# The first attention's loop with another order of work on PE and ScalarE, and block ends without Pool's drain

## The chip, the cores and the metric

The kernel is a Bass program, written by hand, for one core of a Trainium2 chip. The metric is the device time of one execution in microseconds (us). TensorE is called PE, VectorE DVE, ScalarE ACT, GpSimd Pool or POOL, SyncE SP.

## The reference

The reference is two layers of a transformer over x of shape (2, 512, 512): in each layer attention a, a feed-forward part, attention b, and the feed-forward part again, each added to x behind a layernorm. The change touches the order of work in the first attention and the end of all blocks. The first attention has 32 heads over a latent of 4 numbers a token:

```python
C_q = x @ Wq_d + bq_d
C_kv = x @ Wkv_d + bkv_d
q = (C_q @ W_qk + b_qk).reshape(b, s, NUM_HEADS, KV_LAT)
scores = jnp.einsum('bqhd,bkd->bhqk', q, C_kv) / jnp.sqrt(jnp.asarray(KV_LAT, x.dtype))
attn = jax.nn.softmax(scores, axis=-1)
V = (C_kv @ Wv_u + bv_u).reshape(b, s, NUM_HEADS, HEAD_DIM)
out = jnp.einsum('bhqk,bkhd->bqhd', attn, V).reshape(b, s, NUM_HEADS * HEAD_DIM)
return out @ Wo + bo
```

## The kernel before, in words

The program is a row of ten blocks: load, layernorm, attn0a (the first attention), ffn0_after_a, attn0b, ffn0_after_b, attn1a, ffn1_after_a, attn1b, ffn1_after_b. x stays in SBUF as 8 tiles of 128 tokens. In a block each engine runs its own list of instructions, in order, and they meet by semaphores that the program waits on explicitly. At the end of a block every engine drains and all meet at a barrier (the trace puts these instructions at the line of the block's `with ExitStack()`: L249, L1649, L2856 and so on). Behind it `Names.release` (L68) clears the block's semaphores on Pool (L70, which also puts a drain on Pool) and calls a second barrier of all engines (L71), which has a drain on every engine, Pool's too. Pool issues DMAs through its software queue in ffn0, attn0b and attn1b.

`attn0a_block` (L1309) works in 16 steps: one step is a turn of 4 heads (G) for one of the 2 batches. A step has 8 rounds, g = 0 to 7. Scores are computed twice. `scores(step, g)` (L1547) computes them by query, for a quarter of the queries and two heads, with two matmuls of 32 rows into one of two double banks; DVE's `maximum` (L1471) takes the negated maximum over the keys of it. `turn_maxima` (L1543) turns a step's maxima with four transposes, DVE's `shift` adds them to the queries (as one more row of the latent). `scores_by_key(step, u)` (L1560) computes the scores again by key, with one matmul of 32 rows for each of 16 units u, into one of two banks; ACT's `exponential` (L1420) empties it. `times_v` (L1571) multiplies four units with the values, four times a step (8 matmul records each). `project_queries` (L1534, by `mm3` at L37 to L39) makes the next step's queries with three matmuls of 13 rows; ACT's `signed_queries` and DVE's `mix_queries` finish them. `back_to_tokens` (L1583) turns the output, which ACT's `output` has copied, for DVE's `to_tokens`. Projection, turned maxima and turned outputs share one bank, `aux`, in the fixed order of the list `fills`.

The order is written out by hand as one loop over steps and rounds for each engine. It is a pipeline: in the rounds of step s, PE computes the scores by query of s, the scores by key of s - 1, the value products of s - 1 and s - 2, and turns the output of s - 2. PE's order in a round (L1594 to L1613): the scores by query of this round, a pair of scores by key, and then the fills of that round: in g = 0 `turn_maxima` and a value product, in g = 2 a value product and `project_queries`, in g = 4 a value product, in g = 5 `back_to_tokens`, in g = 6 a value product. The partitions decide the row groups of PE: the scores by query take the groups 2a and 2a + 1 with a = g % 2, a unit by key takes group j = u % 4:

```python
rows = slice(GROUP * (2 * a + e), GROUP * (2 * a + e + 1))    # scores, e = 0, 1
rows = slice(GROUP * j, GROUP * (j + 1))                      # scores_by_key, u = 2g - 2 and 2g - 1
```

`scores` of a round waits for the maximum two rounds before, `scores_by_key` of a unit for the exponential two units before.

Of the kernel before, what the change touches and what calls it, by code (L numbers as in the profile page):

```python
# [73 lines left out]
def load_block(nc, m, d):  # L74
# [3 lines left out]
    with ExitStack() as ctx:  # L78
# [5 lines left out]
        loaded, s_starts, s_gate, s_eps = [n.sem(k) for k in ("loaded", "starts", "gate", "eps")]  # L84
        block = ctx.enter_context(nc.Block())

# [35 lines left out]
def layernorm_block(nc, m, prefix):  # L122

    with ExitStack() as ctx:
# [9 lines left out]
        s_xn, s_turned, s_hi, s_lo = [n.sem(k) for k in ("xn", "turned", "hi", "lo")]  # L134
        block = ctx.enter_context(nc.Block())

# [105 lines left out]
def ffn0_chain(nc, m, d, prefix, project=None):  # L242
# [6 lines left out]
    with ExitStack() as ctx:  # L249
# [20 lines left out]
        else:  # L270
# [9 lines left out]
            n.sem(k) for k in ("load", "ones", "bias", "bias_lo", "bias_parts", "y", "x")]  # L280
        block = ctx.enter_context(nc.Block())
        whole = lambda w: w.rearrange("p k o -> p (k o)")
# [304 lines left out]
def ffn1_chain(nc, m, d, prefix, project=False):  # L587
# [11 lines left out]
    with ExitStack() as ctx:  # L599
# [35 lines left out]
        of_experts = lambda t: (2, 0, 1)[t % 3]  # L635
        block = ctx.enter_context(nc.Block())
        half = lambda x, q: x[:, HALF * q:HALF * (q + 1)]
# [671 lines left out]
def attn0a_block(nc, m, d, prefix):  # L1309
# [3 lines left out]

    QLAT, KVLAT, HD = 12, 4, 16
    ROWS = 3 * KVLAT
    MAX_ROW, GROUP = ROWS, 32
    G, TURNS = 4, HEADS // 4
    STEPS = TURNS * BATCH
    N = BATCH * SEQ  # L1320
    NG, NU = 8, QT * G
# [11 lines left out]
    with ExitStack() as ctx:  # L1333
# [32 lines left out]
        s_pv, s_osb, s_recip, s_out = [n.sem(k) for k in ("pv", "osb", "recip", "tokens")]  # L1366
        block = ctx.enter_context(nc.Block())
        LOADS = 6
# [30 lines left out]
        def _(act):  # L1399
# [12 lines left out]
            def signed_queries(step):  # L1412
                act.wait_ge(s_aux, FILL["Q", step])
                if step >= 2:
                    act.wait_ge(s_q, step - 1)
                act.activation(query_part[:, step % 2, :], aux_flat, ACT.Copy, scale=row_kind[:, 2:3])\
                    .then_inc(s_qpart, 1)

            def exponential(step, u):
                kt, j = divmod(u, G)  # L1420
                act.wait_ge(s_by_key, NU * step + u + 1)
                if u == 0 and step >= 2:
                    act.wait_ge(s_pv, QT * (step - 1))
                act.activation(probsT[step % 2][:, kt, j, :, :].rearrange("p t q -> p (t q)"), by_key[u % 2][:, :],  # L1424
                               ACT.Exp).then_inc(s_exp, 1)
# [8 lines left out]
            for step in range(STEPS + 2):  # L1434
                for g in range(NG):
                    if g == 0 and step >= 2:
                        exponential(step - 2, NU - 2)
                        exponential(step - 2, NU - 1)
                    if g >= 1 and 1 <= step <= STEPS:
                        exponential(step - 1, 2 * g - 2)  # L1440
                        exponential(step - 1, 2 * g - 1)
                    if g == 2 and step >= 2:
                        output(step - 2)
                    if g == 3 and step + 1 < STEPS:
                        signed_queries(step + 1)

# [63 lines left out]
        def _(pe):  # L1510
# [81 lines left out]
            pe.wait_ge(s_kmix, 1)  # L1592
            pe.wait_ge(s_ones, 3)
            for step in range(STEPS + 2):  # L1594
                for g in range(NG):
                    if step < STEPS:
                        scores(step, g)
                    if g == 0 and step >= 2:
                        scores_by_key(step - 2, NU - 2)
                        scores_by_key(step - 2, NU - 1)  # L1600
                    if g >= 1 and 1 <= step <= STEPS:
                        scores_by_key(step - 1, 2 * g - 2)
                        scores_by_key(step - 1, 2 * g - 1)
                    if g == 0 and 1 <= step <= STEPS:
                        turn_maxima(step - 1)
                    if g in (0, 2) and step >= 2:
                        times_v(step - 2, 2 + g // 2)
                    if g in (4, 6) and 1 <= step <= STEPS:
                        times_v(step - 1, (g - 4) // 2)
                    if g == 2 and step + 1 < STEPS:  # L1610
                        project_queries(step + 1)
                    if g == 5 and step >= 2:
                        back_to_tokens(step - 2)  # L1613

def attn0b_block(nc, m, d, prefix):
# [32 lines left out]
    with ExitStack() as ctx:  # L1649
# [26 lines left out]
        scores = [n.ps(f"scores{i}", [P, PAIRS, SEQ]) for i in range(2)]  # L1676
# [18 lines left out]
        s_raw = n.sem("raw")  # L1695
        block = ctx.enter_context(nc.Block())

# [528 lines left out]
def attn1a_block(nc, m, d, prefix):  # L2226
# [40 lines left out]
    with ExitStack() as ctx:  # L2267
# [27 lines left out]
        scores = [n.ps(f"scores{i}", [P, PAIRS, SEQ]) for i in range(2)]  # L2295
# [15 lines left out]
        s_copied = [n.sem("copied_first"), n.sem("copied_second")]  # L2311
        block = ctx.enter_context(nc.Block())

# [514 lines left out]
def attn1b_block(nc, m, d, prefix):  # L2828
# [8 lines left out]
    STEPS = TURNS * BATCH  # L2837
# [6 lines left out]
    NG, NU = len(GROUPS), len(BY_KEY)  # L2844
# [11 lines left out]
    with ExitStack() as ctx:  # L2856
# [40 lines left out]
        s_pv, s_osb, s_recip, s_out = [n.sem(k) for k in ("pv", "osb", "recip", "tokens")]  # L2897
        block = ctx.enter_context(nc.Block())
        LOADED = 16 * 4
# [588 lines left out]
```

## Time and profile before

| | us |
|---|---|
| median of 3 runs | 2471.32 |
| lowest and highest | 2469.57, 2484.65 |
| the profiled execution | 2469.07 |
| its span, from the first to the last instruction | 2467.4 |
| PE busy in the span | 2202.6 |
| DVE, ACT, POOL busy | 1448.6, 1121.1, 691.6 |

The profile is of one execution. Times in its rows count from the first instruction. A matmul's end is modelled, so that a busy PE is not PE at its peak; PEld is PE's weight load. "x4 2.27" means four instructions that run together over 2.27 us.
### The profile page before, as it was taken

To read this page: it belongs to the slowest core of one execution; us is meant where nothing else is said; L and a number is where in the kernel's file an instruction comes from. 1 tells how busy PE (TensorE), PEld (TensorE's weight loads), DVE (VectorE), ACT (ScalarE), POOL (GpSimd) and SP (SyncE) were. 2 spreads that over 40 slices of the span, in tenths; PEclk is the share of its full clock that TensorE was granted. 3 is DMA by queue.
4 is the path that set the end of the run, shared out by engine and by line. 5 is a ranking of instruction groups with operands and counts; after the bars stand their busy time and mean duration, and the time that the engine had idled before them with its cause. 6 is when DMAs were issued, how large, how long until landed. Compare 5 with 4: busy or idle time off the path is not lost. (4 is left out here: it accounts for less than half of the span.)

```text
span 2467.4 us, 33960 instructions
## 1 busy us (share of the span) xinstructions
PE 2202.6 (89%) x11760; PEld 1518.8 (62%) x11760; DVE 1448.6 (59%) x2655; ACT 1121.1 (45%) x2710; POOL 691.6 (28%) x871
## 2 busy tenths in 40 slices
PE   4899898878999999999987799999999986899978
PEld 3333356766777777777755666766666764555447
DVE  4787655416665665656645455555555555657746
ACT  2476644214444444444434455545555533325543
POOL 2000000545444444444330111111111121346611
PEclk9699989998999999999999899999999997989989
DMA  2000003661111111111001100000000011443300
GB/s 68 22 1 1 1 22 136 150 146 34 41 46 35 41 46 35 41 39 38 18 35 50 48 32 27 6 32 32 32 32 1 20 48 45 148 98 70 78 22 35
DMA packets 93757, 114.07 MB, mean 46 GB/s; under 512 B 36547, under 2 KB 51267, under 8 KB 91414
## 3 DMA queue, kind: packets, MB, share of 16 engines
q1 hardware_dynamic: 45590, 73.63, 9.2%
q0 software_dynamic: 48000, 38.28, 6.8%
q8 instruction: 98, 1.61, 0.3%
q14 instruction: 69, 0.57, 0.1%
HBM read 84.49 MB, written 27.26 MB: 45 GB/s over the span
## 5 line engine op out<-in xcount | busy, mean ns | idle before, releaser
L1811 POOL TENSOR_TENSOR attn0b_probs<-attn0b_probs,attn0b_recip 128x128 f32<-128x128 f32 (+3 forms) x256 | 192.4, 772 | 223.7 <-DVE attn0b_recip L2050 223.6
L2446 ACT ACTIVATE attn1a_probs<-attn1a_scores,attn1a_negmax 128x128 f32<-128x128 f32 (+3 forms) x256 | 132.6, 523 | 175.5 <-DVE attn1a_negmax L2563 175.5
L1917 ACT ACTIVATE attn0b_probs<-attn0b_scores,attn0b_negmax 128x128 f32<-128x128 f32 (+3 forms) x256 | 132.6, 523 | 150.2 <-DVE attn0b_negmax L2043 149.1
L1477 DVE TENSOR_REDUCE attn0a_negmax<-attn0a_by_query 128x2 f32<-128x1024 f32 x128 | 151.3, 1220 | 37.2 <-PE attn0a_by_query L1556 36.9
L1925 ACT ACTIVATE attn0b_probsT<-attn0b_turned 128x128 f32<-128x128 f32 (+3 forms) x128 | 56.0, 438 | 243.4 <-PE attn0b_turned L2191 242.9
L2204 PE MATMUL attn0b_out<-attn0b_probsT,attn0b_v_now 128*128 128x512 f32 x320 | 153.8, 611 | 10.4 <-DVE attn0b_probsT L2057 10.4
L2376 POOL TENSOR_TENSOR attn1a_q_tok<-attn1a_part_a,attn1a_part_b 128x256 f32<-128x256 f32 x64 | 47.0, 734 | 350.0 <-DVE attn1a_part_b L2588 350.0
L2563 DVE TENSOR_REDUCE attn1a_negmax<-attn1a_scores 128x2 f32<-128x256 f32 (+3 forms) x128 | 105.6, 825 | 52.5 <-PE attn1a_scores L2772 50.6
L2043 DVE TENSOR_REDUCE attn0b_negmax<-attn0b_scores 128x2 f32<-128x256 f32 (+3 forms) x128 | 104.8, 819 | 47.0 <-PE attn0b_scores L2180 46.9
L2784 PE MATMUL attn1a_turned<-ident_f,attn1a_probs 128*128 128x128 f32 x640 | 114.1, 276 | 18.0 <-DVE attn1a_probsT L2571 16.2
L37 PE MATMUL attn0b_aux<-attn0b_wo_hi,attn0b_oT_hi 128*128 128x512 f32 x256 | 125.6, 491 | 1.4 <-DVE attn0b_oT_lo L2061 1.4
L1568 PE MATMUL attn0a_by_key<-attn0a_shifted,attn0a_keys 32*128 32x512 f32 x256 | 105.6, 533 | 18.2 <-ACT probsT_odd L1424 9.5
L2191 PE MATMUL attn0b_turned<-ident_f,attn0b_probs 128*128 128x128 f32 x640 | 95.3, 276 | 22.5 <-POOL attn0b_probs L1811 21.1
L2784 PEld LDWEIGHTS attn1a_turned<-ident_f,attn1a_probs 128*128 128x128 f32 x640 | 76.0, 140 | 56.1 <-ACT attn1a_probs L2446 24.3
L2191 PEld LDWEIGHTS attn0b_turned<-ident_f,attn0b_probs 128*128 128x128 f32 x640 | 75.9, 140 | 47.5 <-POOL attn0b_probs L1811 31.8
L2066 DVE TENSOR_TENSOR x_resident<-x_resident,attn0b_aux 128x512 f32<-128x512 f32 x64 | 44.0, 687 | 103.2 <-PE attn0b_aux L39 103.2
L37 PE MATMUL attn0b_aux<-xnT,attn0b_wq_hi 128*128 128x512 f32 x240 | 101.6, 423 | 2.0 <-ACT attn0b_q_raw L1938 2.0
L2176 PE MATMUL attn0b_scores<-attn0b_kT_hi,attn0b_qT_hi 128*128 128x128 f32 (+3 forms) x256 | 92.2, 360 | 10.6 <-DVE attn0b_qT_lo L2037 10.6
L39 PE MATMUL attn0b_aux<-attn0b_wo_lo,attn0b_oT_hi 128*128 128x512 f32 x256 | 100.6, 393 | 0.0
L38 PE MATMUL attn0b_aux<-attn0b_wo_hi,attn0b_oT_lo 128*128 128x512 f32 x256 | 100.3, 392 | 0.0
L38 PE MATMUL attn0b_aux<-xnT,attn0b_wq_lo 128*128 128x512 f32 x240 | 96.5, 402 | 0.0
L39 PE MATMUL attn0b_aux<-xnT,attn0b_wq_hi 128*128 128x512 f32 x240 | 95.9, 399 | 0.0
(507 smaller groups left out, 6175.2 us busy)
## 6 DMA issues: line engine op xcount, KB each, us to landing
pre<-in_b_o SPq DMA_DIRECT2D x16, 1024.0 KB, 5.6
pre<-in_b_q SPq DMA_DIRECT2D x8, 1024.0 KB, 6.1
pre<-in_b_kv SPq DMA_DIRECT2D x5, 1024.0 KB, 5.6
attn0b_vals<-attn0b_v_out SPq DMA_DIRECT2D x16, 256.0 KB, 4.8
attn0b_keys_hi<-attn0b_part_hi POOLq DMA_DIRECT2D x32, 128.0 KB, 4.8
attn0b_keys_lo<-attn0b_part_lo POOLq DMA_DIRECT2D x32, 128.0 KB, 7.2
attn0b_v_now<-attn0b_vals SPq DMA_DIRECT2D x16, 256.0 KB
attn0b_kT_hi<-attn0b_keys_hi POOLq DMA_DIRECT2D x16, 256.0 KB, 3.1
```

What stands on the lines that cost most here:

```text
L37: pe.matmul(out, lhs[0], rhs[0], start=start, stop=False)
L38: pe.matmul(out, lhs[1], rhs[0], start=False, stop=False)
L39: return pe.matmul(out, lhs[0], rhs[1], start=False, stop=stop)
L1477: dve.tensor_reduce(into, by_query[g % 2][:, :, :], AX.X, ALU.max, negate=True).then_inc(s_max, 1)
L1568: pe.matmul(by_key[u % 2][:, :], keys[rows, bass.ts(b * QT + kt, P)], shifted[rows, step % 2, :], start=True, stop=True).then_inc(s_by_key, 1)
L1811: pool.tensor_tensor(x, x, recip[:, r % 2, e:e + 1].broadcast_to([P, (qt + 1) * P]), ALU.mult).then_inc(s_scaled, 1)
L1917: act.activation(probs[:, r % 2, e, 0:width], scores[r % 2][:, e, 0:width], ACT.Exp, bias=negmax[:, r % 2, e:e + 1], accum_out=sums[:, r % ...
L2191: last = pe.transpose(turned[:, e, k, :], probs[:, r % 2, e, bass.ts(k, P)], m.ident[:, :])
L2204: last = pe.matmul(out[:, :, :].rearrange("v g q -> v (g q)"), v_now[:, b, k, :], probsT[:, at % 2, k, :, :].rearrange("p g q -> p (g q)") ...
L2446: act.activation(probs[:, r % 2, e, 0:width], scores[r % 2][:, e, 0:width], ACT.Exp, bias=negmax[:, r % 2, e:e + 1], accum_out=sums[:, h % ...
L2563: dve.tensor_reduce(negmax[:, r % 2, :], scores[r % 2][:, :, 0:(qt + 1) * P], AX.X, ALU.max, negate=True).then_inc(s_max, 1)
L2784: last = pe.transpose(turned[:, k, :], probs[:, r % 2, e, bass.ts(k, P)], m.ident[:, :])
```

## The change

Three things change. On PE the scores by query move one place ahead: those of round 0 are issued ahead of the loop, and each round issues its pair of scores by key, then the scores by query of the next round, then its fills. `project_queries` moves from round 2 to round 1, and `signed_queries` on ACT from round 3 (behind its exponentials) to round 2, ahead of `output`. And every block of the program (eight places in the code, ten blocks) is opened with `no_gpsimd_drain=True`, by which the drain of Pool at the end of the block is left out; the other engines still drain and all engines meet at a barrier of semaphores. `Names.release` is as it was. DVE's list in attn0a isn't changed.

```diff
-        block = ctx.enter_context(nc.Block())
+        block = ctx.enter_context(nc.Block(no_gpsimd_drain=True))
...
                     if g >= 1 and 1 <= step <= STEPS:
                         exponential(step - 1, 2 * g - 2)
                         exponential(step - 1, 2 * g - 1)
+                    if g == 2 and step + 1 < STEPS:
+                        signed_queries(step + 1)
                     if g == 2 and step >= 2:
                         output(step - 2)
-                    if g == 3 and step + 1 < STEPS:
-                        signed_queries(step + 1)
...
             pe.wait_ge(s_ones, 3)
+            scores(0, 0)
             for step in range(STEPS + 2):
                 for g in range(NG):
-                    if step < STEPS:
-                        scores(step, g)
                     if g == 0 and step >= 2:
                         scores_by_key(step - 2, NU - 2)
                         scores_by_key(step - 2, NU - 1)
                     if g >= 1 and 1 <= step <= STEPS:
                         scores_by_key(step - 1, 2 * g - 2)
                         scores_by_key(step - 1, 2 * g - 1)
+                    after = NG * step + g + 1
+                    if after < NG * STEPS:
+                        scores(after // NG, after % NG)
                     if g == 0 and 1 <= step <= STEPS:
                         turn_maxima(step - 1)
...
-                    if g == 2 and step + 1 < STEPS:
+                    if g == 1 and step + 1 < STEPS:
                         project_queries(step + 1)
```

## Rows read from the trace of the kernel before

**Rows 1.** Stretches: us, busy PE PEld DVE ACT POOL (instructions), PEclk, DMA
```profile
82.00:96.00 14.00, 13.07 (x49) 4.97 (x47) 8.63 (x9) 7.58 (x15) 0.00 (x0) 0.50 0.00 0
...
138.00:152.00 14.00, 12.79 (x80) 5.10 (x78) 11.42 (x13) 9.98 (x20) 0.00 (x0) 1.00 0.00 1
```

**Rows 2.** Waits, 96 to 294 us: who waited for whom, us, times, longest
```profile
DVE attn0a_negmax L1477 <- PE attn0a_by_query L1556: 33.7, 36, 2.2
...
PEld attn0a_by_key L1568 <- ACT attn0a_probsT L1424: 23.5, 47, 1.0
PEld attn0a_by_key L1568 <- ACT probsT_odd L1424: 23.3, 47, 0.9
```

**Rows 3.** Timeline of one step: start, us, engine, line, operation, [idle before]
```profile
143.74 0.50 PE L1556 MATMUL attn0a_by_query<-attn0a_keys,attn0a_queries 32*128 32x512 f32 x2
...
143.82 0.50 PE L1568 MATMUL attn0a_by_key<-attn0a_shifted,attn0a_keys 32*128 32x512 f32 x2
143.90 0.22 PEld L1556 LDWEIGHTS attn0a_by_query<-attn0a_keys,attn0a_queries 32*128 32x128 f32 x2
144.13 0.42 PE L1556 MATMUL attn0a_by_query<-attn0a_keys,attn0a_queries 32*128 32x512 f32 x2
...
144.32 2.27 ACT L1424 ACTIVATE attn0a_probsT<-attn0a_by_key 128x512 f32<-128x512 f32 x4 [1.46 <-PE attn0a_by_key L1568]
...
144.97 0.98 PE L1568 MATMUL attn0a_by_key<-attn0a_shifted,attn0a_keys 32*128 32x512 f32 x2 [0.42 <-ACT attn0a_probsT L1424]
...
145.88 1.06 PE L1577 MATMUL attn0a_out<-probsT_odd,attn0a_values 128*32 128x512 f32 x8
...
146.88 0.49 PE L37 MATMUL attn0a_aux<-attn0a_lat_hi,attn0a_wqk_hi 13*128 13x512 f32 x1
...
147.02 0.60 ACT L1431 ACTIVATE attn0a_o_sb<-attn0a_out 128x512 f32<-128x512 f32 x1 [0.42 <-PE attn0a_out L1577]
...
147.68 0.39 PE L1568 MATMUL attn0a_by_key<-attn0a_shifted,attn0a_keys 32*128 32x512 f32 x1
...
148.76 0.99 PE L1568 MATMUL attn0a_by_key<-attn0a_shifted,attn0a_keys 32*128 32x512 f32 x2 [0.45 <-ACT attn0a_probsT L1424]
...
150.68 0.61 PE L1568 MATMUL attn0a_by_key<-attn0a_shifted,attn0a_keys 32*128 32x512 f32 x2
...
151.89 0.98 PE L1568 MATMUL attn0a_by_key<-attn0a_shifted,attn0a_keys 32*128 32x512 f32 x2
...
153.80 0.50 PE L1568 MATMUL attn0a_by_key<-attn0a_shifted,attn0a_keys 32*128 32x512 f32 x2
...
155.02 0.98 PE L1568 MATMUL attn0a_by_key<-attn0a_shifted,attn0a_keys 32*128 32x512 f32 x2
...
155.93 0.66 PE L1544 MATMUL attn0a_aux<-ident_f,attn0a_negmax 128*128 128x128 f32 x4
...
156.51 1.07 PE L1577 MATMUL attn0a_out<-attn0a_probsT,attn0a_values 128*32 128x512 f32 x8
...
157.58 0.49 PE L1568 MATMUL attn0a_by_key<-attn0a_shifted,attn0a_keys 32*128 32x512 f32 x2
```

**Rows 4.** attn1b's end: count, ns min/median/max, first, last start; next block's row
```profile
L2856 POOLq DRAIN  x1: 11202/11202/11202, 2369.6 to 2369.6; - x1
...
L2856 DVEq DRAIN  x1: 456/456/456, 2372.5 to 2372.5; - x1
...
2381.71 0.34 SPq L642 DMA_DIRECT2D ffn_after_b_bias<-in_ffn_bias  x1
```

**Rows 5.** Other Pool drains: attn0b, both ffn0 blocks, and the release (L70, L71)
```profile
L1649 POOLq DRAIN  x1: 5598/5598/5598, 1288.5 to 1288.5; - x1
...
L249 POOLq DRAIN  x2: 467/1477/2487, 383.5 to 1313.3; - x2
...
L70 POOLq DRAIN  x11: 60/105/133, 11.1 to 2466.9; - x11
...
L71 POOLq DRAIN  x11: 34/34/46, 11.3 to 2467.1; - x11
```

More of the change, by code:

```diff
@@ L134, in layernorm_block @@
         s_xn, s_turned, s_hi, s_lo = [n.sem(k) for k in ("xn", "turned", "hi", "lo")]
-        block = ctx.enter_context(nc.Block())
+        block = ctx.enter_context(nc.Block(no_gpsimd_drain=True))
         @block.vector
@@ L280, in ffn0_chain @@
             n.sem(k) for k in ("load", "ones", "bias", "bias_lo", "bias_parts", "y", "x")]
-        block = ctx.enter_context(nc.Block())
+        block = ctx.enter_context(nc.Block(no_gpsimd_drain=True))
         whole = lambda w: w.rearrange("p k o -> p (k o)")
@@ L635, in ffn1_chain @@
         of_experts = lambda t: (2, 0, 1)[t % 3]
-        block = ctx.enter_context(nc.Block())
+        block = ctx.enter_context(nc.Block(no_gpsimd_drain=True))
         half = lambda x, q: x[:, HALF * q:HALF * (q + 1)]
@@ L1366, in attn0a_block @@
         s_pv, s_osb, s_recip, s_out = [n.sem(k) for k in ("pv", "osb", "recip", "tokens")]
-        block = ctx.enter_context(nc.Block())
+        block = ctx.enter_context(nc.Block(no_gpsimd_drain=True))
         LOADS = 6
@@ L1695, in attn0b_block @@
         s_raw = n.sem("raw")
-        block = ctx.enter_context(nc.Block())
+        block = ctx.enter_context(nc.Block(no_gpsimd_drain=True))
         def query_bank(c):
@@ L2311, in attn1a_block @@
         s_copied = [n.sem("copied_first"), n.sem("copied_second")]
-        block = ctx.enter_context(nc.Block())
+        block = ctx.enter_context(nc.Block(no_gpsimd_drain=True))
         def half(y, heads, h):
@@ L2897, in attn1b_block @@
         s_pv, s_osb, s_recip, s_out = [n.sem(k) for k in ("pv", "osb", "recip", "tokens")]
-        block = ctx.enter_context(nc.Block())
+        block = ctx.enter_context(nc.Block(no_gpsimd_drain=True))
         LOADED = 16 * 4
```

## The prediction

> **What bounds the kernel now.** I first read where the changed code runs. The table of stretches shows the loop of the first attention at full clock: in 14 us PE is busy 12.79, DVE 11.42 and ScalarE 9.98 [rows 1]. No engine is full except perhaps PE, and a busy PE here is mostly short matmuls that wait. So I read the waits of the loop's 198 us next: DVE waits 33.7 us for score matmuls, while the weight loads of the by-key scores wait 23.5 + 23.3 us for ScalarE's exponentials [rows 2]. Two parties wait for PE and PE waits for one of them. To see which wait sets the step I went through one step of the timeline, by the starts of the by-key pairs (two matmuls that fill the two banks the exponentials empty) [rows 3].
>
> I number the rounds g = 0 to 7. The pairs of rounds 1 to 7 and of the next round 0 start at 143.82, 144.97, 147.68, 148.76, 150.68, 151.89, 153.80, 155.02; the next step's first one is at 157.58. The stretches from pair to pair are: R1 1.15, R2 2.71, R3 1.08, R4 1.92, R5 1.21, R6 1.91, R7 1.22, R0 2.56, in sum 13.76 us, one step.
>
> These stretches have a simple inside. Without a value product a round is the ring between PE and ScalarE: pair at 143.82, exponential at 144.32 (+0.50), next pair at 144.97 (+0.65): about 1.2 us. With one it is PE's own order: the pair's second matmul starts 0.49 after the first (0.98 for two, 0.49 each [rows 3]), the value product 0.91 after the pair's start (144.97 to 145.88), and the next instruction 1.00 behind that (145.88 to 146.88): 1.91. R2 has the query projection behind the value product as well: the pair has to wait from 146.88 to 147.68, 0.80 more. R0 has the transpose of the maxima (0.58, from 155.93 to 156.51) ahead of its value product. So the step is PE's order plus ScalarE's ring, and DVE's 33.7 us of waiting are slack: its busy 11.42 of 14 us is 11.2 in a step of 13.76.
>
> The other place is the end of the second layer's second attention: DVE's own drain there ends at 2372.5 + 0.46 = 2372.96, Pool's began at 2369.6 and takes 11.20 us, and the next block's first instruction is at 2381.71 [rows 4].
>
> **Part 1, the score matmuls in front of the fills.** Nothing is added or taken away: the same 16 score matmuls a step are issued after a round's by-key pair and before its fills, one round ahead. What changes is who stands beside whom. A score matmul of round g uses the 32-row groups 0, 1 (g even) or 2, 3 (g odd); the by-key pair of round g uses 0, 1 (g odd) or 2, 3 (g even). Before, the scores of round g stand next to the pair of round g: four different groups, and the trace shows them starting at 143.74 and 143.82 and ending together [rows 3]. After, the scores of round g + 1 follow the pair of round g: the same two groups. The trace has this case too: the scores at 144.13 follow the pair of 143.82 in its groups; the pair ends at 144.32 and the scores at 144.13 + 0.42 = 144.55. So they cost 0.23 us behind a pair, bounded by 0 (other groups) and 0.31 (start to start). I take 0.23. In rounds without a value product this hides in the ring's wait of some 1.2 us. In R4, R6 and R0 it stands between the pair and the fill, on the path; in R2 as well.
>
> The value product's own time stays, and so do the weight loads. What it gives: DVE gets its scores a fill earlier. This shortens only DVE's waits, which are slack, with one exception: in R0 the shift of the queries can run at once behind the transposed maxima, but PE's 0.58 + 1.00 of transpose and value product fill the same time.
>
> **Part 2, queries a round sooner.** In R1 the three projection matmuls stand behind the pair and the scores and end before the next pair is let go at +1.15 (0.23 of scores, then 0.80 in row group 0, while that pair uses groups 2 and 3). The cover is ScalarE's ring. R2 then is pair, scores, value product: 0.91 + 0.23 + 1.00 = 2.14 instead of 2.71. If the cover were gone it would cost its 0.80 again. ScalarE's signed queries go ahead of the copy of the output; both wait in one queue. The copy comes 1.14 behind the value product (145.88 to 147.02) and takes 0.60; now the next pair starts 1.00 behind the value product, so its exponential could run at +1.50 but ScalarE is busy until +1.74 or so; with the overlap of ScalarE's instructions I take +1.64, and the next pair follows 0.65 later: R3 becomes 2.29 - 1.00 = 1.29 instead of 1.08.
>
> The sum of a step: R1 0; R2 -0.57; R3 +0.21; R4 +0.23; R5 +0.03 (the transpose of the output, 0.58, now starts 0.65 behind the pair's start and ends at 1.23); R6 +0.20; R7 0; R0 0.91 + 0.23 + 0.58 + 1.00 = 2.72, +0.16. Together **+0.26 us** a step, 14.02. DVE with 11.2 stays below it. For 13 full steps that is 3.4 us; the last step has no projection to hide but pays the scores, some 0.6. At the clock of half speed [rows 1] both the 0.23 and the 0.80 grow, which I count as nothing. Part 1 and 2 together: **+4.0 us**.
>
> For the cost of the scores a rule of the Trainium skill speaks against the change: TensorE: Matmul & The Clock Gate, in the section "The mechanism" of its part on row and column tiling, says that a weight load overlaps with matmuls in flight only where the row group differs. By that rule a load of 0.22 us would come on top of each 0.23. The trace doesn't agree: the load of the second scores starts at 143.90, while the pair of the same groups runs from 143.82 to 144.32 [rows 3].
>
> **Part 3, block ends.** Each of the ten blocks ends with a drain on every engine and a barrier; the change leaves Pool's drain out there. In nine blocks it is hidden: attn0b's ends at 1288.5 + 5.6 = 1294.1, more than 10 us ahead of the last engine, and the eight others also end before the last engine comes [rows 5]. In attn1b it is the last: the barrier could start at 2372.96 rather than at 2369.6 + 11.2 = 2380.8. That is **-7.9 us**, if nothing takes its place. Behind every block the release of the semaphores still has two drains on Pool, 0.06 to 0.13 and 0.03 to 0.05 us [rows 5]; they have so far always run behind the long one. Their price without it is not in the trace: from 0.1 us, as they are, to the whole of the long ones (the rival below). I take them as they are, the nearest rows, because the long drain is not waiting for work: Pool's instructions are done by then. The barrier without a drain may need one more short instruction per engine: 0 to 1 us for ten blocks, I take 0.5.
>
> **The sum.** The profiled execution took 2469.07 us (span 2467.4); 2469.07 + 4.0 - 7.9 + 0.5 = 2465.7, I say 2465.5. The median of the runs shown is 2.3 us above that execution, less than they differ among themselves.
>
> **The rivals.**
> A, DVE was the bound after all: with scores ahead its waits vanish and a step falls to DVE's 11.2 us. That is -2.5 for some 14 steps, -36, with Part 3 2425 us. For it speaks the 33.7 us of waiting; against it that the eight stretches close without DVE.
> B, the scores cost nothing behind the pair: without four times 0.23 a step is 13.1, -9 us over 14 steps; with -7.9 2452 us. For it: matmuls of other groups do start within 0.1 us; against it the case at 144.13.
> C, slower: the drain's work moves to the two drains of the release. There it stands behind the barrier, so that no engine's work covers it: attn1b pays 11.2 instead of 7.9 and attn0b 5.6 instead of nothing, and the first ffn's 0.5 [rows 5]. Part 3 is then 3.3 + 5.6 + 0.5 = +9.4 instead of -7.9, and the time 2469.07 + 9.4 + 4.0 = 2482. It decides from the point where these drains together exceed 3.9 us. For it: the release has plain drains on Pool. That would be a change that doesn't do what it says: no block would end without Pool's drain.
> D, the rule above: four loads of 0.22 a step would come on top, 12 us over 14 steps, 2478 us. The sentences on the trace speak against it.
>
> **How the numbers follow.** My forecast 0.52, A 0.11, B 0.14, C 0.18, D 0.05. About 1% (25 us) is what a measurement of this kernel can tell from no change, and all but A lie within it. The forecast by itself reaches from 2458 to 2473 (R3 and the scores are good to 0.3 a step). For 8 times in 10 the range has to take in B and C, whose sums are 2452 and 2482: 2450 to 2482. Faster by over 1%: A, 0.11. Slower by over 1% would take C and a loop that also loses a microsecond a step: 0.06. The rest, 0.83, is within 1%.
>
> **What would show it.** In the changed profile: the value product starts some 1.14 instead of 0.91 behind the pair's start; a stretch from pair to pair with a value product is about 2.1, R2 no longer 2.7; the step is 13.8 to 14.2; DVE still waits some 2 to 3 us a step, now in fewer places. attn1b's barrier comes within 0.2 us of DVE's end, and the release's Pool drains stay below 0.5 us. A step below 13 us, or a Pool drain of several us behind the barrier, proves me wrong.

## The result and the profile after

The changed kernel took 2511.16 us (median of 21 runs, 2489.09 to 2528.13), the kernel before 2496.32 us beside it (21 runs, 2464.02 to 2514.11). The ratio is 1.0101, with a 95% interval of 1.0068 to 1.0135: slower, where I had forecast 2465.5 us and a range up to 2482. The ratios here and below leave out runs more than 1.5% above the fastest of their kernel, so they are not the quotients of the medians, which are over all runs. The three runs of before that stood ahead of the prediction lay at the fast end of what the kernel before does; 7 of the 21 lie between 2464 and 2485, the rest up to 2514.

The profiled execution of the changed kernel took 2515.12 us, with a span of 2513.2 us, 45.8 more than before. The table of stretches of the changed kernel shows where they are (columns as in [rows 1]): the whole loop of the first attention, then the loop's stretches between changes of the granted clock, then one step at either clock.

```profile
82.10:364.30 282.20, 266.28 (x1171) 100.23 (x1170) 170.29 (x180) 155.63 (x286) 0.00 (x0) 0.69 0.00 1
...
145.60:200.30 54.70, 50.75 (x294) 19.91 (x296) 43.71 (x47) 38.94 (x72) 0.00 (x0) 1.00 0.00 1
200.30:244.70 44.40, 43.36 (x162) 16.34 (x155) 24.61 (x26) 19.86 (x37) 0.00 (x0) 0.50 0.00 1
244.70:299.20 54.50, 50.55 (x294) 19.90 (x295) 43.58 (x47) 38.86 (x72) 0.00 (x0) 1.00 0.00 1
299.20:371.00 71.80, 64.92 (x226) 23.38 (x219) 26.29 (x32) 33.59 (x62) 0.20 (x1) 0.50 0.01 3
...
121.76:142.94 21.18, 20.66 (x79) 7.77 (x83) 11.56 (x13) 9.86 (x18) 0.00 (x0) 0.50 0.00 0
172.03:186.00 13.97, 12.98 (x79) 5.10 (x82) 11.28 (x12) 9.75 (x18) 0.00 (x0) 1.00 0.00 0
```

The same stretch of the kernel before:

```profile
81.40:317.90 236.50, 214.27 (x1172) 81.00 (x1172) 168.23 (x181) 154.85 (x286) 0.00 (x0) 0.89 0.00 1
```

The loop is 45.7 us longer (282.2 against 236.5), which is the whole difference. PEclk is the column to look at: 0.69 over the loop against 0.89. By the records of the granted clock the loop spends 173.0 us at 0.50 (1.2 GHz) instead of 50.0: the clock first comes up at 145.6 us (in the execution of before at 100.7), and it falls back twice, each time behind some 54.6 us at 1.00 (2.4 GHz). Nothing else in the table changes with it: in a step DVE is busy 11.56 and 11.28 us at the two clocks, ACT 9.86 and 9.75, the DMAs not at all, and PE was busy 50.75 of the 54.70 us ahead of the first fall. A step takes 13.97 us at full clock and 21.18 at half. So, by an estimate, 123 us more at half clock cost 123 x (1 - 13.97/21.18) = 41.9 us, and 13 steps that are 0.21 longer at full clock (13.97 against 13.76) 2.7: 44.6 of the 45.7. This holds for these two executions. Between the medians lie only 14.8 us, because most executions of the kernel before lose clock as well, as the runs beside the experiments show.

At full clock the step runs as I had worked it out. The timeline of one step (columns as in [rows 3]):

```profile
172.92 0.50 PE L1569 MATMUL attn0a_by_key<-attn0a_shifted,attn0a_keys 32*128 32x512 f32 x2
...
174.10 0.98 PE L1569 MATMUL attn0a_by_key<-attn0a_shifted,attn0a_keys 32*128 32x512 f32 x2
...
174.59 0.73 PE L1557 MATMUL attn0a_by_query<-attn0a_keys,attn0a_queries 32*128 32x512 f32 x2
...
175.25 1.07 PE L1578 MATMUL attn0a_out<-attn0a_probsT,attn0a_values 128*32 128x512 f32 x8
...
176.25 0.50 PE L1569 MATMUL attn0a_by_key<-attn0a_shifted,attn0a_keys 32*128 32x512 f32 x2
...
177.52 0.98 PE L1569 MATMUL attn0a_by_key<-attn0a_shifted,attn0a_keys 32*128 32x512 f32 x2 [0.54 <-ACT probsT_odd L1425]
...
179.66 0.50 PE L1569 MATMUL attn0a_by_key<-attn0a_shifted,attn0a_keys 32*128 32x512 f32 x2
```

The scores now stand between the pair of by-key scores and the value product, which starts 1.15 behind the pair (174.10 to 175.25; 0.91 in [rows 3]). R2 is 174.10 to 176.25 = 2.15, R3 1.27, R4 2.14. In the waits from 146 to 200 us, at full clock, DVE waits for three things (columns as in [rows 2]):

```profile
DVE attn0a_negmax L1478 <- PE attn0a_by_query L1557: 4.1, 9, 1.1
DVE attn0a_recip L1491 <- PE attn0a_aux L1588: 4.1, 4, 1.0
DVE attn0a_shifted L1484 <- PE attn0a_aux L1545: 3.5, 4, 0.9
```

That is 11.7 us in 54, or 3.0 a step. The scores' share in it is 4.1 x 13.97 / 54 = 1.1 a step, where [rows 2] have 33.7 in 198 us, 2.3 a step, and the part of it at full clock (143 to 198 us) 7.6 in 55, 1.9 a step. DVE got its scores sooner, and the step did not become shorter by it.

At the end of attn1b Pool's drain is gone, to be held against [rows 4] (drains of its block line, then the next block's first instruction from the timeline, then the drains of the release, as in [rows 5]):

```profile
L2859 DVEq DRAIN  x1: 456/456/456, 2425.2 to 2425.2; - x1
```
```profile
2425.23 0.42 DVE L3137 TENSOR_TENSOR attn1b_tok<-attn1b_aux,attn1b_recip 128x256 f32<-128x256 f32 x1
2426.66 0.34 SPq L642 DMA_DIRECT2D ffn_after_b_bias<-in_ffn_bias  x1
```
```profile
L70 POOLq DRAIN  x11: 55/98/122, 11.2 to 2512.8; - x11
...
L71 POOLq DRAIN  x11: 34/40/51, 11.4 to 2512.9; - x11
```

From the end of DVE's drain to the next block it is 2425.2 + 0.46 to 2426.66, 1.0 us; in [rows 4] 2372.96 to 2381.71, 8.75. The 7.75 us are gained, and the release's drains stay at 0.12 us or below. The traces of the experiments repeat it: from DVE's last instruction of attn1b to the next block it is 1.0 us with Part 3 alone and with Parts 2 and 3, and 8.8 with Part 2 alone and with the change without Part 3.

So the gain at the block end is real, yet outside the loop both executions take 2231 us. Most of it is lost again in blocks whose order the change leaves alone: from the first to the last instruction on their tiles, attn1b takes 291.7 instead of 287.4 us and attn0b 906.8 instead of 904.4. In the other traces of this study these two lie between 287.1 and 290.6 and between 903.8 and 914.5, with Pool's drain and without it; I read nothing from them.

### The profile page after: what moved, and what is told of

Same layout as the page of the kernel before. It is cut to its first block and busy times, and to the rows that moved or that the text cites. A ratio compares the mean times of both kernels' runs of the same rounds, so it can differ in the third digit from the quotient of the medians.

```text
span 2513.2 us, 33990 instructions
## 1 busy us (share of the span) xinstructions
PE 2259.4 (90%) x11760; PEld 1541.1 (61%) x11760; DVE 1451.3 (58%) x2655; ACT 1122.9 (45%) x2710; POOL 692.7 (28%) x871
## 5 line engine op out<-in xcount | busy, mean ns | idle before, releaser
L2566 DVE TENSOR_REDUCE attn1a_negmax<-attn1a_scores 128x2 f32<-128x256 f32 (+3 forms) x128 | 105.6, 825 | 52.2 <-PE attn1a_scores L2775 50.4
L1569 PEld LDWEIGHTS attn0a_by_key<-attn0a_shifted,attn0a_keys 32*128 32x128 f32 x256 | 43.4, 233 | 133.2 <-issue 56.1
L1569 PE MATMUL attn0a_by_key<-attn0a_shifted,attn0a_keys 32*128 32x512 f32 x256 | 110.9, 647 | 15.1 <-ACT probsT_odd L1425 7.6
L37 PE MATMUL attn0b_aux<-xnT,attn0b_wq_hi 128*128 128x512 f32 x240 | 101.3, 422 | 2.0 <-ACT attn0b_q_raw L1941 2.0
L1425 ACT ACTIVATE attn0a_probsT<-attn0a_by_key 128x512 f32<-128x512 f32 x128 | 69.5, 595 | 62.2 <-PE attn0a_by_key L1569 60.7
```

The lines of the kernel that those rows point to most:

```text
L37: pe.matmul(out, lhs[0], rhs[0], start=start, stop=False)
L1569: pe.matmul(by_key[u % 2][:, :], keys[rows, bass.ts(b * QT + kt, P)], shifted[rows, step % 2, :], start=True, stop=True).then_inc(s_by_key, 1)
L2566: dve.tensor_reduce(negmax[:, r % 2, :], scores[r % 2][:, :, 0:(qt + 1) * P], AX.X, ALU.max, negate=True).then_inc(s_max, 1)
```

## The experiments

The question was why the clock falls. Each experiment is timed against the kernel before on the same chip; the chips differ between experiments, so it is their ratios that can be held against each other. Half-clock times are those of the loop in the profiled execution, from the records of the granted clock; a step is from one shift of the queries to the next. The first expectations set CLOCK (the new order in the loop keeps PE at half clock for longer) against DRAIN (the block ends cost the time) and CHANCE (the clock falls by chance, whatever the kernel). The later ones set DENSITY (the same matmuls in a longer step let the granted clock fall) against GROUPS (it falls because the scores follow a pair in the same row groups of PE).

**The three parts, one at a time.** First the change with Part 3 undone, Pool's drain back in all blocks:

```diff
-        block = ctx.enter_context(nc.Block(no_gpsimd_drain=True))
+        block = ctx.enter_context(nc.Block())
```

> The change without its Part 3: Pool drains at every block's end again. Theory CLOCK (the loop's new order keeps PE at half clock for more steps; the drains are a gain of some 8 us): attn1b's barrier waits some 8 us for Pool again, and the ratio to the kernel before is that of the change plus 0.003, about 1.013. Rival DRAIN (the block ends cost the time): about 1.000, and the loop has few steps at half clock.

It took 2519.98 us (6 runs), ratio 1.0169 (1.0111 to 1.0227); the interval overlaps that of the change, so that the whole times don't price the drains. The drain is back, as long as in [rows 4]:

```profile
L2859 POOLq DRAIN  x1: 11207/11207/11207, 2421.4 to 2421.4; - x1
...
L2859 DVEq DRAIN  x1: 458/458/458, 2424.2 to 2424.2; - x1
```

Its loop takes 279.9 us, with 164.9 at half clock: the loss sits in the loop with or without Part 3, and DRAIN falls.

Part 3 alone (the kernel before, without Pool's drain at the block ends):

> Part 3 alone, the loop as before. By my working 7.4 to 7.9 us less: ratio 0.997, the step 13.76 at full clock. If the drains' work came back behind the barrier: ratio 1.000 to 1.004, with a drain of several us at the release.

2485.79 us, ratio 0.9984 (0.9934 to 1.0033): by time alone not to be told from nothing, nor from the 0.997 expected. The profiled execution (2507.42 us, the longest of the twelve) shows something else, since its loop is the loop of the kernel before, letter by letter:

```profile
83.24:353.73 270.49, 250.17 (x1172) 92.74 (x1172) 169.58 (x180) 154.93 (x286) 0.00 (x0) 0.72 0.00 1
```

152.1 us of it are at half clock (50.0 in the profiled execution of before). Its last full-clock steps take 13.77, its half-clock steps 20.65. So the loop of the kernel before can lose the clock too, in some executions; the one that I had predicted from had kept it. The runs of before say the same: over the 78 runs beside the experiments, the mean granted clock of a run goes from 0.928 to 0.955, and the time goes with it (2511.92 and 2512.14 us at 0.928, 2462.74 to 2467.14 at 0.955).

Part 2 alone (the kernel before with the queries a round sooner, on PE and on ACT):

```diff
+                    if g == 2 and step + 1 < STEPS:
+                        signed_queries(step + 1)
                     if g == 2 and step >= 2:
                         output(step - 2)
-                    if g == 3 and step + 1 < STEPS:
-                        signed_queries(step + 1)
...
-                    if g == 2 and step + 1 < STEPS:
+                    if g == 1 and step + 1 < STEPS:
                         project_queries(step + 1)
```

> Part 2 alone: queries a round sooner, scores where they were, drains kept. By my working a full-clock step falls by the projection's 0.57 to 0.8 us, to 13.0 to 13.2. Theory CLOCK by the scores: the clock in the loop is like before, ratio 0.995 to 0.997. If the sooner queries are what keeps the clock low: over 1.005. Rival CHANCE (the clock falls by chance, whatever the kernel): ratio 0.996 with a clock in the loop that differs from before either way.

2458.84 us, ratio 0.9909 (0.9872 to 0.9947): faster, and by more than the 0.995 to 0.997 expected. From the third step on all are 13.17 to 13.22 us at full clock, the loop takes 223.5 us and 33.5 of it are at half clock.

Part 1 alone (the kernel before with the scores one round ahead, behind the pair):

```diff
+            scores(0, 0)
             for step in range(STEPS + 2):
                 for g in range(NG):
-                    if step < STEPS:
-                        scores(step, g)
...
+                    after = NG * step + g + 1
+                    if after < NG * STEPS:
+                        scores(after // NG, after % NG)
```

> Part 1 alone: scores ahead of the fills, queries where they were, drains kept. By my working a full-clock step is 14.6 to 14.9 (four times 0.23 more, and the queries' 0.80 stays on the path). Theory CLOCK by the scores: more than half of the loop's steps at half clock, ratio 1.015 to 1.025. Rival CHANCE: ratio 1.006, some 1 us for each step and no more.

2564.82 us, ratio 1.0349 (1.0288 to 1.0410): the slowest of all, beyond the 1.015 to 1.025 expected. 283.9 of the loop's 331.7 us are at half clock, and no step is wholly at full clock, so that the 14.6 to 14.9 us of a full-clock step could not be read:

```profile
82.10:413.79 331.69, 312.88 (x1170) 114.28 (x1170) 171.34 (x181) 155.20 (x286) 0.00 (x0) 0.57 0.00 1
225.16:247.63 22.47, 21.69 (x79) 8.04 (x83) 11.46 (x12) 9.76 (x18) 0.00 (x0) 0.50 0.00 0
```

Part 1 is the part that costs, and Part 2 takes some of its cost back. CHANCE falls with it: the mean granted clock is 0.905 to 0.913 in the six runs of Part 1 alone and 0.951 to 0.957 in the twelve of Part 2 alone.

**The row groups.** The change, with the by-key units of a half taken in another order, so that the scores follow a pair of other row groups:

```diff
-                kt, j = divmod(u, G)
+                kt, j = u // G, (u + 2) % G
```

(in `exponential` and in `scores_by_key`.)

> The whole change, but the by-key units take row groups 2, 3, 0, 1 in place of 0, 1, 2, 3, so that the scores that now follow a pair are in the two other groups. Theory GROUPS (scores behind a pair of their own groups cost 0.23 us each and keep the clock low): the value product starts 0.91 instead of 1.14 behind the pair, a full-clock step is 13.0 to 13.3, the clock is like before, ratio 0.991 to 0.995. If the low clock comes from the rest of the order: the step is 13.1 at full clock, but more than half of the steps stay at half clock, ratio about 1.003.

2456.95 us, ratio 0.9909 (0.9870 to 0.9948). The table of stretches for one step, then three rows of its timeline:

```profile
182.96:196.08 13.12, 11.55 (x79) 4.19 (x82) 11.32 (x13) 9.65 (x19) 0.00 (x0) 1.00 0.00 1
```
```profile
185.03 0.98 PE L1569 MATMUL attn0a_by_key<-attn0a_shifted,attn0a_keys 32*128 32x512 f32 x2
185.53 0.50 PE L1557 MATMUL attn0a_by_query<-attn0a_keys,attn0a_queries 32*128 32x512 f32 x2
185.96 1.06 PE L1578 MATMUL attn0a_out<-attn0a_probsT,attn0a_values 128*32 128x512 f32 x8
```

The scores now start together with the pair's second matmul (185.53), and the value product starts 0.93 behind the pair instead of 1.15. The step is 13.12, the clock stays at 1.00 from the third step to the last shift of the queries, and 52.2 us of the loop, ahead of that and behind it, are at half clock. So the 0.22 a round behind a pair of the same groups are shown. Whether the clock fell for the groups themselves or for the length of the step was still open.

**Length of the step against row groups.** Part 2 alone, slowed by cutting ACT's copy of the output into 8 pieces:

```diff
-                act.activation(o_sb[:, step % 2, :, :], out[:, :, :], ACT.Copy).then_inc(s_osb, 1)
+                for i in range(8):
+                    part = bass.ts(i % 2, P // 2)
+                    last = act.activation(o_sb[:, step % 2, i // 2, part], out[:, i // 2, part], ACT.Copy)
+                last.then_inc(s_osb, 1)
```

> Part 2 alone (the loop whose steps were 13.2 us, all but two at full clock), but ScalarE copies the output in 8 pieces of 64 columns instead of one of 512, some 1.0 to 1.8 us more a step on the ring; PE's work and its row groups stay. Step 14.2 to 15.0 at full clock. Theory DENSITY (the clock falls where the same matmuls are spread over a longer step): several stretches at half clock in the loop, as in the change, and a ratio of 1.01 or more. Rival GROUPS (it falls because matmuls of one row group stand behind each other): every step at full clock, 16 steps of 1.0 to 1.8 us more than Part 2 alone, ratio 0.997 to 1.003.

2477.92 us, ratio 1.0005 (0.9963 to 1.0047). The edit was too small: the step became 13.65, still shorter than the 13.76 of before, and the profiled loop kept its clock (56.6 us at half). By the profile it did not tell the theories apart. The times lean to DENSITY: six of its twelve runs took 2482.09 us or more, at a mean granted clock down to 0.938, while Part 2 alone never took more than 2464.52, at 0.951 or above.

The change with more matmuls, the score matmuls of rounds 0 and 4, which the change issues in rounds 7 and 3, issued three times (they write the same values again):

```diff
-                for e in range(2):
+                for e in (0, 1) * (3 if g in (0, 4) else 1):
```

> The whole change, with the scores that are issued in rounds 3 and 7 computed three times over the same bank (8 more matmuls a step, in rounds where PE waits for ScalarE). Step 13.97 to 14.2 at full clock. Theory DENSITY: less of the loop at half clock than the change's 173 us of 282, ratio below the change's. Rival GROUPS: as much at half clock or more, ratio 1.010 to 1.015.

2466.42 us, ratio 0.9956 (0.9918 to 0.9994): with eight more matmuls in each step the changed kernel became 1.4% faster by the ratios (0.9956 against 1.0101) and 1.8% by the medians (2466.42 against 2511.16; the two sets of runs don't overlap). The loop and one step:

```profile
83.08:320.57 237.49, 231.07 (x1286) 94.81 (x1286) 171.25 (x180) 154.94 (x286) 0.00 (x0) 0.91 0.00 1
186.10:200.08 13.98, 13.90 (x87) 5.85 (x90) 11.46 (x12) 9.75 (x18) 0.00 (x0) 1.00 0.01 2
```

The step is the changed kernel's to 0.01 us, the scores still follow a pair of their own groups, but from the third step to the last shift the loop stays at full clock (40.6 us at half instead of 173.0, all ahead of that or behind it). GROUPS falls here.

The other way round: Part 2 and Part 3, with the copy in 14 pieces, so that the step becomes as long as the changed kernel's in an order without its row groups:

```diff
-                act.activation(o_sb[:, step % 2, :, :], out[:, :, :], ACT.Copy).then_inc(s_osb, 1)
+                for kt, width in enumerate((32, 32, 43, 43)):
+                    for lo in range(0, P, width):
+                        part = slice(lo, min(lo + width, P))
+                        last = act.activation(o_sb[:, step % 2, kt, part], out[:, kt, part], ACT.Copy)
+                last.then_inc(s_osb, 1)
```

> The order of e8 (queries sooner, scores where they stood before, no drain of Pool at the block ends), with ScalarE's copy of the output cut into 14 pieces, so that a step should take 13.9 to 14.1 us, the length of a full-clock step of the changed kernel (13.97), with the same matmuls in it. DENSITY (the same matmuls spread over a longer step let the granted clock fall): stretches at half clock come back in the middle of the loop, more than 60 us of the loop's length beside its start, and the time is 2465 to 2520. GROUPS (the clock falls because the scores stand beside a pair of their own row groups): the order is the one in which they don't, so all steps from the third on stay at full clock at some 14.0 us; half clock in the loop at most 55 us; e8's 2451.8 plus 13 times 0.8, 2458 to 2466.

2534.64 us (4 runs), ratio 1.0182 (1.0089 to 1.0275). 262.9 of the loop's 307.3 us are at half clock; no step is wholly at full clock, but a stretch of the timeline shows what the slowed ring costs there:

```profile
139.17 0.98 PE L1572 MATMUL attn0a_by_key<-attn0a_shifted,attn0a_keys 32*128 32x512 f32 x2
...
141.08 0.50 PE L1572 MATMUL attn0a_by_key<-attn0a_shifted,attn0a_keys 32*128 32x512 f32 x2
141.25 1.42 ACT L1434 ACTIVATE attn0a_o_sb<-attn0a_out 128x32 f32<-128x32 f32 x14
...
143.21 0.99 PE L1572 MATMUL attn0a_by_key<-attn0a_shifted,attn0a_keys 32*128 32x512 f32 x2 [1.40 <-ACT probsT_odd L1424]
```
```profile
81.44:388.71 307.27, 281.52 (x1172) 102.80 (x1172) 170.67 (x180) 167.46 (x494) 0.00 (x0) 0.57 0.00 1
```

The copy takes 1.42 instead of 0.60 and R3 is 141.08 to 143.21, 2.13, instead of the 1.30 of Parts 2 and 3 with the copy in one piece (below); the step at full clock, worked out from it, is 13.20 + 0.83 = 14.03. As DENSITY had it, and more so: I had expected over 60 us at half clock beside the start, and 2465 to 2520 us.

The same with the repeated scores of the run with more work:

> e9 (the order of e8, the copy of the output in 14 pieces, a step of some 14.0 us at full clock), with the score matmuls of rounds 0 and 4 issued three times, the edit that brought the changed kernel back to full clock. DENSITY: at the same step of 13.9 to 14.2 us the eight more matmuls of a step keep the granted clock up: from the third or fourth step on the loop is at full clock, half clock in the loop at most 75 us instead of e9's 262.9, and the time is 2455 to 2475, 60 to 80 us below e9's 2534.6. If the half clock in e9 comes from the slowed ring or the many small copies themselves, the matmuls added in two rounds don't help: half clock in the loop stays above 150 us and the time above 2500.

2479.02 us, ratio 0.9971 (0.9927 to 1.0014): 55.6 us below the median without them, which was timed on another chip (60 to 80 were expected, and 2455 to 2475 us). The loop, and a step of it:

```profile
84.40:333.70 249.30, 230.56 (x1288) 93.64 (x1288) 169.21 (x181) 166.81 (x494) 0.00 (x0) 0.85 0.00 1
150.92:164.94 14.02, 13.08 (x87) 5.48 (x89) 11.30 (x13) 10.47 (x32) 0.00 (x0) 1.00 0.00 1
```

75.6 us at half clock where the run without them has 262.9, just past the 75 that I had set: full-clock steps of 14.03, and between them steps of about 15.1 with one short dip each. So the slowed ring and the small copies by themselves don't account for the 262.9 us. Why the short dips remain is not shown.

**The versions that gain.** Part 2 and Part 3 without Part 1:

> Parts 2 and 3 without Part 1: queries a round sooner, scores where they were, block ends without Pool's drain. Every theory: steps of 13.2 us, full clock in the loop but for its start, attn1b's end 8 us sooner than in Part 2 alone: some 2450 us, ratio 0.986 to 0.989.

2451.82 us (7 runs), ratio 0.9899 (0.9848 to 0.9950), the fastest median of the study and faster than both kernels; its ratio can't be told from the 0.9909 of Part 2 alone. The step is 13.20 at full clock; the table of stretches and the pairs of R2 to R4:

```profile
182.36:195.56 13.20, 12.35 (x79) 4.81 (x81) 11.29 (x13) 9.63 (x19) 0.00 (x0) 1.00 0.00 1
```
```profile
184.47 0.99 PE L1568 MATMUL attn0a_by_key<-attn0a_shifted,attn0a_keys 32*128 32x512 f32 x2
...
186.39 0.50 PE L1568 MATMUL attn0a_by_key<-attn0a_shifted,attn0a_keys 32*128 32x512 f32 x2
...
187.69 0.99 PE L1568 MATMUL attn0a_by_key<-attn0a_shifted,attn0a_keys 32*128 32x512 f32 x2 [0.57 <-ACT probsT_odd L1424]
```

R2 is 184.47 to 186.39 = 1.92 and R3 1.30; in [rows 3] they are 2.71 and 1.08.

The kernel before with the repeated scores, and the fastest one with them:

> The kernel before, with the score matmuls of rounds 0 and 4 issued three times (the same values written again), nothing else. DENSITY: the loop stays at full clock from its second or third step on, a step is 13.8 to 14.0 us, half clock in the loop at most 55 us, and the runs lie close together at the fast end of those of the kernel before, 2462 to 2478, ratio 0.988 to 0.996, although each step has 8 more matmuls. GROUPS, or work that simply costs its time: a step is 0.2 to 0.5 us longer and the half-clock stretches are as long as in the kernel before, so ratio 1.001 to 1.006 with the same spread of runs.

> e8 with the score matmuls of rounds 0 and 4 issued three times. DENSITY: e8's loop is at full clock from its third step on already, so only the start of the loop can gain: full clock one step sooner (second step 14 to 15 us instead of 18.1), against 13 times 0 to 0.4 us for the longer steps: 2446 to 2456, ratio 0.986 to 0.992. GROUPS: nothing to win, a step 0.2 to 0.5 us longer, 2454 to 2460.

The first took 2472.58 us, ratio 0.9969 (0.9927 to 1.0012). Its ten runs lie between 2467.65 and 2481.28, while the thirteen of before beside it spread from 2463.36 to 2520.67; the step is 13.78 with all from the third on at 1.00, and 44.6 us of the loop are at half clock:

```profile
186.66:200.44 13.78, 13.04 (x87) 5.44 (x83) 11.20 (x14) 9.75 (x18) 0.00 (x0) 1.00 0.01 2
```

So eight more matmuls a step cost it no time, and none of its executions was as long as nine of those thirteen; the ratio itself lies just outside the 0.988 to 0.996 expected. The second took 2459.86 us (4 runs), ratio 0.9871 (0.9776 to 0.9967), not to be told from the 0.9899 without them. Here the expectation missed in the profile and in the median (2446 to 2456): the second step was not shortened to 14 to 15 us but ran wholly at half clock,

```profile
100.38:119.80 19.42, 19.42 (x87) 8.29 (x91) 11.57 (x13) 9.86 (x18) 0.00 (x0) 0.50 0.01 1
```

although by the profile PE had no idle time in it. When the clock comes up at the start of the loop is not explained by DENSITY: two kernels with the same loop (Part 2 alone, and Parts 2 and 3) differ there as well, with second steps of 14.37 and 18.11.

**What they say together**, by matmul records in a step and the step at full clock:

| kernel | matmuls | step, us | loop at half clock, us | of it from the third to the last shift |
|---|---|---|---|---|
| scores behind other groups | 79 | 13.12 | 52.2 | 0 |
| Part 2 | 79 | 13.21 | 33.5 | 0 |
| Part 2 and Part 3 | 79 | 13.20 | 49.1 | 1.2 |
| Part 2, copy in 8 pieces | 79 | 13.65 | 56.6 | 4.5 |
| before, and Part 3 alone (same loop) | 79 | 13.76, 13.77 | 50.0, 152.1 | 11.1, 108.9 |
| the change | 79 | 13.97 | 173.0 | 109.6 |
| Parts 2 and 3, copy in 14 pieces | 79 | 14.03 (worked out) | 262.9 | 214.5 |
| Parts 2 and 3, repeated scores | 87 | 13.21 | 68.6 | 16.9 |
| before, repeated scores | 87 | 13.78 | 44.6 | 0 |
| the change, repeated scores | 87 | 13.98 | 40.6 | 0 |
| copy in 14 pieces, repeated scores | 87 | 14.03 | 75.6 | 27.3 |

In each, 20 to 40 us at half clock lie ahead of the third shift of the queries and 14 to 24 behind the last one. With 79 matmuls the stretch between them loses more to the half clock as the step grows, whichever engine makes it longer; with 87 in the same length the loss is gone or mostly gone. (The 16.9 of Parts 2 and 3 with repeated scores are the late rise told above, which runs into the third step, and 1.8 us at the end; no fall lies between.) All runs, and not the profiled ones alone, bear it out: their mean granted clock is 0.916 to 0.938 for the change and 0.952 to 0.960 with repeated scores, 0.910 to 0.916 with the copy in 14 pieces and 0.939 to 0.950 with repeated scores. That the clock goes by how closely PE's matmuls follow one another in this loop is shown by these runs. What it is in PE's activity that decides, they don't show: the repeated matmuls add work to a step and fill pauses of PE at the same time.

## Why the prediction was wrong

**The step that failed** is the sentence in Part 1 and 2: "At the clock of half speed [rows 1] both the 0.23 and the 0.80 grow, which I count as nothing." It takes the course of the granted clock from the execution of before as given, and asks only what a half-clock step costs. The change of the course was the result: between the two profiled executions 123 us more at half clock, an estimated 42 us, where Parts 1 and 2 together had +4.0. The runs put the cause into my own term: Part 1's 0.23 makes the step longer with the same matmuls in it, and the loop before, at 13.76, already lost the clock in some executions.

**Part 1's price** at full clock was right in size. The value product starts 1.15 behind the pair (1.14 forecast), and the step is 13.97 (14.02). With the scores behind a pair of other groups it is 0.93 and the step 13.12: the 0.23 is the price of the shared groups. The cost that mattered was the one at the clock, as Part 1 alone shows: 3.5%, with 283.9 us of the loop at half clock.

**Part 2** came out at full clock as worked out, R2 2.15 (2.14) and R3 1.27 (1.29). By itself, without Part 1's 0.23, it gives -0.79 in R2 and +0.22 in R3, my 0.80 and 0.21, and the step goes from 13.76 to 13.20. Its gain for the whole kernel, 0.9%, is more than 0.56 x 13 = 7.3 us, and I had no term for the rest, which lies in the clock too: its twelve runs stand within 11 us (2453.93 to 2464.52) at a mean granted clock of 0.951 to 0.957, where those of before beside them go from 2464 to 2514 at 0.928 to 0.955.

**Part 3** was right at its place: -7.75 at attn1b against -7.9, nothing moved behind the barrier. The whole times don't measure it. The medians with and without it differ by 8.8 us (the change) and 7.0 (Part 2), but they were not timed side by side and the intervals of their ratios overlap; in the kernel before the ratio is 0.9984 (0.9934 to 1.0033).

**The rivals.** A is refuted: DVE still waits 3.0 us in each full-clock step. B fell for the change as it is, and holds once the groups are others: 13.12, where B had 13.1. C is refuted: Pool's drains behind the barrier stay at 0.12 us or less. (Its sum had left out the longest of Pool's drains, the one at the end of attn0a's list, 12.51 us from 38.6 us on, which was hidden there too.) D, the rule of the Trainium skill on weight loads (TensorE: Matmul & The Clock Gate, "The mechanism"), would have put the value product 0.91 + 0.23 + 0.22 = 1.36 behind the pair; the trace has 1.15, and doesn't agree with it here. None of the four had a lower clock in it: of the two that were slower than the forecast, C was a mechanism of the block ends and D one of the weight loads.

**The base** of the sum, 2469.07 us, stood on an execution whose loop had kept its clock. The 21 runs of before have a median of 2496.32. So of the 45.7 us between forecast and measured median 27.3 were there before anything was changed, and they are the same failure: a course of the clock read from one execution and taken as given. The short dips to half clock in that trace (3.4 us each, at 107.5, 121.1, 220.1 and 233.8 us, in steps of 14.7 to 15.8) were there to be read: a loop that already lost the clock now and then.

## What to carry to other kernels

Before an edit lengthens a step of a loop of small matmuls, read PEclk over the whole loop, not in one clean stretch: here short dips in mid-loop, and runs of one kernel that spread by 2%, were the sign that the time of a step is also the price of the clock. An order that saved PE time was then worth more than its microseconds, one that cost 0.2 us a step cost 1%, and scores of 32 rows cost 0.22 us more behind a pair of the same row groups than behind a pair of others (1.15 against 0.93). Test the parts of a change apart: one part gained 0.9% here and another lost 3.5%.

## What the runs showed of the hardware

Repeated matmuls made a kernel faster: eight more in a step of 13.98 us, and 173.0 us at half clock became 40.6, 2511.16 us 2466.42. PE's busy share in the profile doesn't rank the cases: the step that kept the clock with the copy in 8 pieces, below, is busy 12.36 of 13.65 us, the changed kernel's 12.98 of 13.97.

```profile
185.08:198.73 13.65, 12.36 (x79) 4.82 (x82) 11.30 (x13) 10.09 (x26) 0.00 (x0) 1.00 0.01 1
```

The Trainium skill (TensorE: Matmul & The Clock Gate, "A second HAM failure mode: psum-queue depth-cycling") tells of a kernel whose PE pauses briefly between groups of matmuls and whose clock goes back and forth between its two levels for it. The trace of the changed kernel agrees in what the clock does: 0.50 and 1.00 by turns, changing at 145.6, 200.3, 244.7 and 299.2 us, with PE busy 50.75 of the 54.70 us ahead of the first fall.

Pool's drain at the end of attn1b takes 11.20 and 11.21 us in two traces, and where it is left out nothing behind the barrier takes its time over: Pool's drains there take 0.12 us or less.
